# Row tiles by way of memory, and three finishing steps on GpSimd, in a four-layer graph attention kernel

### Which function is being tuned?

```python
# layer 2 (layer 3 the same with slope 0.01)
Wh = h @ W
e = (Wh @ a1)[:, None] + (Wh @ a2)[None, :]
e = leaky_relu(e, negative_slope=0.2)
scores = where(adj > 0, e, -9e15)
h_prime = softmax(scores, axis=1) @ Wh
x = layernorm(x + elu(h_prime))
# layer 4
agg = einsum('ji,jd->id', adj, x)
x = layernorm(x + relu(agg @ U.T / adj.sum(axis=0)[:, None]))
```

### What does the change do?

For stripes 8 to 23 SyncE stores `row_cols` (the stripe's two row terms, 16 values of 4 bytes a partition) to a scratch in memory and loads it back to all partitions as the two row tiles. The four matmuls and four copies of these stripes go. The row maxima run 13 tiles ahead, not 9. GpSimd does the normalising product and the two weight products of every stripe but the last. Some tiles go from VectorE's score to ScalarE's: in layer 1's last stripe ScalarE has 40, not 16, and in the first stripes of layers 2 and 3 it has all of the last eight, not four. The list of VectorE's tiles in the middle stripes keeps its 23 entries, some one or two places earlier. ScalarE's parts of the finishing move by up to two tiles.

```diff
-AHEAD = 9
+AHEAD = 13
+EARLY_CHUNKS = 57
-MAX_TILES = (2, 5, 7, 10, 13, 15, 19, 21, 24, 26, 31, 34, 37, 40, 43, 46, 49, 52, 55, 58, 60, 61, 63)
+MAX_TILES = (2, 5, 7, 10, 13, 15, 19, 21, 24, 26, 31, 34, 36, 39, 42, 45, 47, 50, 53, 55, 58, 61, 63)
 # by_relu
-        if L == 0 and s == NS - 1:
-            return u % 4 == 0
-        if L == 0 and u >= TS // 2:
+        if L == 0 and s < NS - 1 and u >= TS // 2:
             return u % 2 == 0
         if L > 0 and s == 0 and u >= 5 * SB:
-            return u % 2 == 0
+            return u % 2 == 0 or u >= SPLIT
...
+    def rows_by_dma(S):
+        return S >= NS
 # SyncE
+            def rows_from_columns(S):
+                v, n = version(S, True), rows_before(S)
+                sp.wait_ge(prep_done, v + 1)
+                if n > 0:
+                    sp.wait_ge(s1_in, 16 * n)
+                    sp.wait_ge(r2_in, 16 * n)
+                sp.dma_start(row_dram[n % 2, :, :].rearrange("q (b p) -> p q b", p=P), row_cols[:, :, :],
+                             allow_slow_non_contiguous=True).then_inc(row_stored, 16)
+                sp.wait_ge(row_stored, 16 * (n + 1))
+                sp.wait_ge(relu_score, relus_to[TS * (S - 1) - 1])
+                sp.wait_ge(max_score, maxes_to[TS * (S - 1) + SPLIT - 1])
+                sp.dma_start(rows[:, S % 2, 0, :], row_dram[n % 2, 1:2, :].to_broadcast([P, W])).then_inc(s1_in, 16)
+                sp.dma_start(rows[:, v % 2, 1, :], row_dram[n % 2, 0:1, :].to_broadcast([P, W])).then_inc(r2_in, 16)
...
                 sp.dma_start(chunk(g).rearrange("p b w -> p (b w)"), mask_dram[at, :, :])\
                   .then_inc(chunk_in[slot_of[g]], 16)
+                if (g - SLOTS) % SB == SB - 2 and NS <= (g - SLOTS) // SB + 1 < NS * LAYERS:
+                    rows_from_columns((g - SLOTS) // SB + 1)
 # GpSimd, power
+                pool.tensor_tensor(xs, acc_sb[:, :, 0:F], e_small[:, 5, :].unsqueeze(2).to_broadcast([P, SB, F]), ALU.mult)\
+                    .then_inc(x_done, 1)
+                if L < LAYERS - 1:
+                    pool.wait_ge(x_done, S + 1)
+                    for i, to in enumerate((e_x, e_o)):
+                        by = wa_rows[:, L + 1, i, :].unsqueeze(1).to_broadcast([P, SB, F])
+                        pool.tensor_tensor(to[:, :, :], xs, by, ALU.mult).then_inc(x_times[i], 1)
 # ScalarE, relu; VectorE's score waits for both loads in the same way
-                if jb < 4:
+                if jb < 4 and rows_by_dma(S):
+                    act.wait_ge(s1_in, 16 * (rows_before(S) + 1))
+                elif jb < 4:
                     act.wait_ge(fill_copied, fill_no[("s1", S, 1)] + 1)
 # VectorE, finish_rows
-                if i == 7:
+                if i == 7 and S == NS * LAYERS - 1:
...
-                    if i == 8:
-                        dve.wait_ge(x_done, S + 1)
-                        then(dve.tensor_tensor(ex, xs, wide_rows(L + 1, 0, SB), ALU.mult))
                     if i == 9:
+                        dve.wait_ge(x_times[0], S + 1)
                         then(dve.tensor_reduce(s_col[:, (L + 1) % 2, blocks], ex, AX_X, ALU.add))
-                    if i == 10:
-                        then(dve.tensor_tensor(o, xs, wide_rows(L + 1, 1, SB), ALU.mult))
 # VectorE, finish_at for layers 2 and 3
-                return (6, 7, 9, 12, 14, 15, 20, 23, 25, 26, 28, 30)
+                return (8, 9, 11, 13, 15, 16, 20, 23, 25, 26, 28, 30)
 # TensorE and ScalarE, for the row tiles of every stripe from 8 on
-                            if L > 0 and u in LATE_R2_AT:
-                                r2_fill(version(S), LATE_R2_AT.index(u))
...
-                            if u in s1_at:
-                                s1_fill(S + 1, s1_at.index(u))
-                            if u in r2_at:
-                                r2_fill(version(S + 1, True), r2_at.index(u))
+                            if not rows_by_dma(S + 1) and u in S1_AT0:
+                                s1_fill(S + 1, S1_AT0.index(u))
+                            if not rows_by_dma(S + 1) and u in R2_AT0:
+                                r2_fill(version(S + 1, True), R2_AT0.index(u))
```

More of the change, by code:

```diff
@@ L103, in version_of, with turn_at @@
         return version(k // TS, k % TS < split_of(k // TS))
-    TURN_AT = (1, 3)
+    def turn_at(L, s):
+        return (1, 3) if L == 0 or s == NS - 1 else (1, 4)
     def early_turn_at(S):
@@ L115, in build @@
     S1_AT0, R2_AT0 = (58, 59), (60, 61)
-    S1_AT, R2_AT = (59, 60), (61, 62)
-    LATE_R2_AT = (49, 51)
     HSUM_AT = 40
@@ L120, in build, with rows_before @@
     COLUMNS_AT = 31
+    LAST_FIRST = 54
     LAST_TROW_AT = {33: 0, 35: 1, 36: 2}
-    ELU_AT, SQUARE_AT = 9, 17
+    ELU_AT, SQUARE_AT = (9, 11, 11), (17, 17, 17)
+    def rows_by_dma(S):
+        return S >= NS
+    def rows_before(S):
+        return max(0, S - NS)
     def trow_at(u):
@@ L140, in build @@
             for u in range(TS):
-                if S > 0 and u in TURN_AT:
-                    count_fill(("turn", S - 1, TURN_AT.index(u)))
+                if S > 0 and u in turn_at(L, s):
+                    count_fill(("turn", S - 1, turn_at(L, s).index(u)))
                 if s == NS - 1 and L < LAYERS - 1 and trow_at(u):
@@ L151, in build @@
                         count_fill(("parts", version(S)))
-                    if L > 0 and u in LATE_R2_AT:
-                        count_fill(("r2", version(S), LATE_R2_AT.index(u)))
                 if S < NS * LAYERS - 1:
-                    s1_at, r2_at = (S1_AT0, R2_AT0) if S < NS - 1 else (S1_AT, R2_AT)
                     if u == PARTS_AT:
                         count_fill(("parts", version(S + 1, True)))
-                    if u in s1_at:
-                        count_fill(("s1", S + 1, s1_at.index(u)))
-                    if u in r2_at:
-                        count_fill(("r2", version(S + 1, True), r2_at.index(u)))
+                    if not rows_by_dma(S + 1) and u in S1_AT0:
+                        count_fill(("s1", S + 1, S1_AT0.index(u)))
+                    if not rows_by_dma(S + 1) and u in R2_AT0:
+                        count_fill(("r2", version(S + 1, True), R2_AT0.index(u)))
                 if two_part(S) and u in early_turn_at(S):
@@ L172, in row_maxima_at @@
                 return []
-            if u >= TS - AHEAD:
-                return [(S + 2, u - TS + AHEAD)]
+            if u > LAST_FIRST:
+                return [(S + 2, n) for n in range(AHEAD) if LAST_FIRST + 1 + n * (TS - LAST_FIRST - 1) // AHEAD == u]
             return [(S + 1, n) for n in range(SPLIT) if 6 + n * 7 // 8 == u]
@@ L188, in row_maxima_at @@
             return [(S + 1, u + AHEAD)]
-        first = [(S + 1, n) for n in range(AHEAD, 53)] + [(S, n) for n in range(SPLIT, TS)]
-        jobs = first + [(S + 1, n) for n in range(53, TS)]
+        first = [(S + 1, n) for n in range(AHEAD, EARLY_CHUNKS)] + [(S, n) for n in range(SPLIT, TS)]
+        jobs = first + [(S + 1, n) for n in range(EARLY_CHUNKS, TS)]
         return [job for i, job in enumerate(jobs) if i * (TS - AHEAD) // len(jobs) == u]
@@ L208, in build @@
         mask_dram = nc.dram_tensor("mask_bytes", [CH, P, SB * W], I8, kind="Internal")
+        row_dram = nc.dram_tensor("row_scratch", [2, 2, W], F32, kind="Internal")
         adj_chunks = adj.rearrange("(s b p) (c w) -> s c p b w", p=P, b=SB, w=W)
@@ L354, in build @@
         x_done = sem("x_done")
+        x_times = [sem(f"x_times{i}") for i in range(2)]
         st_done = sem("st_done")
@@ L359, in build @@
         x_summed = sem("x_summed")
+        row_stored = sem("row_stored")
+        s1_in = sem("s1_in")
+        r2_in = sem("r2_in")
         parts_done = sem("parts_done")
@@ L473, in power @@
                 pool.tensor_tensor(e_small[:, 5, :], e_small[:, 4, :], half[:, :], ALU.pow).then_inc(pow_done, 1)
+                if S == NS * LAYERS - 1:
+                    return
+                L, s = S // NS, S % NS
+                xs = x_cur[:, SB * s:SB * s + SB, :]
+                pool.wait_ge(pow_done, S + 1)
+                pool.tensor_tensor(xs, acc_sb[:, :, 0:F], e_small[:, 5, :].unsqueeze(2).to_broadcast([P, SB, F]), ALU.mult)\
[5 more added lines that the diff above has]
+                        pool.tensor_tensor(to[:, :, :], xs, by, ALU.mult).then_inc(x_times[i], 1)
             def x_to_sums(L, c):
@@ L649, in _ @@
                         k = TS * S + u
+                        lag = 1 if L == 0 or s == NS - 1 else 2
                         expo(k)
@@ L659, in _ @@
                         if S > 0:
-                            if u - 1 in TURN_AT and not two_part(S - 1):
-                                copy_turned("turn", S - 1, TURN_AT.index(u - 1))
-                            if u == ELU_AT:
+                            if u - lag in turn_at(L, s) and not two_part(S - 1):
+                                copy_turned("turn", S - 1, turn_at(L, s).index(u - lag))
+                            if u == ELU_AT[L]:
```

(39 more changed lines are left out.)

### What did one profiled run look like?

The page is one execution under the profiler, slowest core; times in us unless marked ns, Lnnn a source line. Parts: engine busy times, 40 slices in busy tenths (PEclk is TensorE's granted clock), DMA queues, the critical chain, the costliest instruction groups (busy, mean ns, idle before and its releaser), DMA issues.

```text
span 3493.0 us, 86458 instructions
## 1 busy us (share of the span) xinstructions
PE 3272.3 (94%) x36772; PEld 1453.8 (42%) x36772; DVE 3118.4 (89%) x4924; ACT 2969.7 (85%) x2990; POOL 410.1 (12%) x414
## 2 busy tenths in 40 slices
PE   3899999999999898999999999899999999998998
PEld 2333333333333333444444443334444444444776
DVE  6989898898987999999999997999999999978887
ACT  1898778787887668999999999898999999987876
POOL 2001010010110431000000002510000000000233
PEclk8899999999999999999999999999999999999999
DMA  9998787787873111112112221111222222223763
GB/s 146 134 206 127 116 122 119 111 121 115 123 116 98 50 62 62 69 68 77 71 72 74 74 74 71 63 63 62 74 74 74 74 74 74 74 74 110 262 256 97
DMA packets 118083, 347.46 MB, mean 99 GB/s; under 512 B 15296, under 2 KB 84928, under 8 KB 84928
## 3 DMA queue, kind: packets, MB, share of 16 engines
q0 software_dynamic: 67584, 67.12, 21.0%
q1 hardware_dynamic: 45984, 270.62, 20.9%
q10 hardware_dynamic: 4128, 4.19, 0.6%
HBM read 474.02 MB, written 69.21 MB: 156 GB/s over the span
## 4 chain that ended last, share of the span: by engine, by line
PE 41%; issue 21%; ACT 19%; DVE 16%; POOL 2%; SPq 0%; DMA 0%; DVEq 0%; ACTq 0%; POOLq 0%
PE banks L1234 15%; ACT prob L633 14%; PE banks L1221 9%; DVE scrap L796 7%; PE banks L1242 5%; PE banks L1329 5%; ACT banks L622 4%; DVE banks L876 4%; PE banks L1209 3%; POOL e_small L529 1%; ACT rows L545 1%; PE banks L1155 1%; PE banks L1196 1%; DVE adj_f L1033 0%; PE banks L1117 0%
## 5 line engine op out<-in xcount | busy, mean ns | idle before, releaser
L796 DVE CUSTOM_DVE_ANT_0 scrap<-t_row,ring 128x1024 int8<-128x1024 f32 x1536 | 1824.0, 1226 | 12.1 <-ACT t_row L637 3.9
L1234 PE MATMUL banks<-prob,h_mem 128*64 128x512 f32 x6144 | 1625.8, 609 | 48.3 <-ACT prob L633 26.3
L633 ACT ACTIVATE prob<-banks,at_col 128x1024 f32<-128x1024 f32 x912 | 1014.2, 1112 | 156.5 <-PE banks L1221 151.2
L1221 PEld LDWEIGHTS banks<-big_diag,ring 128*64 128x64 fp8e4 x24576 | 762.8, 110 | 714.6 <-issue 446.3
L1221 PE MATMUL banks<-big_diag,ring 128*64 128x128 bf16 x24576 | 974.6, 222 | 73.3 <-DVE banks L876 72.7
L876 DVE SCALAR_TENSOR_TENSOR banks<-rows,nb_col 128x1024 f32<-128x1024 f32 x624 | 806.7, 1297 | 263.6 <-ACT prob L633 207.1
L622 ACT ACTIVATE banks<-rows,tb_col 128x1024 f32<-128x1024 f32 x912 | 1019.5, 1118 | 9.7
L633 ACT ACTIVATE prob<-banks,t_col 128x1024 f32<-128x1024 f32 x624 | 692.1, 1109 | 87.4 <-PE banks L1221 87.0
L1209 PEld LDWEIGHTS banks<-rows_sb,sel 3*128 3x128 bf16 x1824 | 85.5, 91 | 748.0 <-ACT banks L622 518.8
L1234 PEld LDWEIGHTS banks<-prob,h_mem 128*64 128x64 f32 x6144 | 308.0, 136 | 186.0 <-ACT prob L633 128.3
L1209 PE MATMUL banks<-rows_sb,sel 3*128 3x512 bf16 x1824 | 355.1, 386 | 5.3 <-ACT banks L622 4.2
(11 more groups left out here) (176 smaller groups left out, 986.2 us busy)
## 6 DMA issues: line engine op xcount, KB each, us to landing
ring<-mask_bytes SPq DMA_DIRECT2D x192, 1024.0 KB, 4.8
ring<-in_adj POOLq DMA_DIRECT2D x128, 512.0 KB, 12.4
mask_bytes<-ring SPq DMA_DIRECT2D x64, 1024.0 KB, 4.6
out_x<-x_cur SPq DMA_DIRECT2D x8, 256.0 KB, 3.7
prob<-in_L_gnn_a SPq DMA_DIRECT2D x6, 0.2 KB, 6.7
prob<-in_L_gnn_W SPq DMA_DIRECT2D x3, 16.0 KB, 6.6
h_mem<-in_L_gnn_entity_embs ACTq DMA_DIRECT2D x1, 0.2 KB, 13.4
x_cur<-in_x ACTq DMA_DIRECT2D x1, 0.2 KB, 24.8
```

The costliest lines, as they stand in the source:

```text
L633: act.activation(prob[:, k % PROBS, :], z(k), ACT.Exp, bias=shift[:, lp, jb:jb + 1]).then_inc(exp_done, 1)
L796: dve.tensor_tensor_reduce(scrap[:, no % 2, :], t_row[:, W * c:W * c + W], chunk(g)[:, b, :], 1.0, -3.0e38, ALU.subtract, ALU.max, part_ma ...
L1221: last = pe.matmul(into[F * i:F * i + F, P * b:P * b + P], edges8(g)[:, b, at:at + F], big_diag[:, :], start=False, stop=False, skip_group ...
L1234: last = pe.matmul(banks[F * h:F * h + F, 6, :], x_aug[:, jb, :], prob[:, k % PROBS, BANK * h:BANK * h + BANK], start=fresh, stop=False, s ...
```

### How fast was the old version?

| | before |
|---|---|
| time, median of 3 | 3494.2 us |
| profiled execution: its own time, its span | 3494.83 us, 3493.0 us |
| TensorE busy | 3272.3 us, 94% |
| VectorE busy | 3118.4 us, 89% |
| ScalarE busy | 2969.7 us, 85% |
| GpSimd busy | 410.1 us, 12% |
| chain that ended last | TensorE 41%, issue 21%, ScalarE 19%, VectorE 16% |

### Did it help?

Run time went up by 1.8%.

| | before | after |
|---|---|---|
| time, median of 4 runs each | 3495.53 us | 3556.93 us |
| profiled span | 3493.0 us | 3557.5 us |
| ratio, with 95% interval | | 1.0176 [1.0156, 1.0196] |

A forecast was written before the change was run, and what follows sets the result against it. ScalarE and TensorE were taken to share the limit in the steady stripes of layers 2 and 3. Gains of 30 us there and 11 us at layer 1's end and the first stripes sum to 41 us: 3453 us, range 3420 to 3490.

The forecast's parts named there:

- The sum of the gain: Whole kernel: 30 us from middle stripes and 11 us from layer 1's last and two first stripes, 41 us in all.
- The step that failed first: Stripe boundaries: store and reads may fill 12 to 18 us against 15 us; only a risk, chance of slower 0.14.
- The price of being late: Stripe boundaries: rows 4 us late at each of 15 cancel the gain and stall all engines, about 3515 us.
- The second step: Finishing: three VectorE steps of 0.68 to 0.71 us go to idle GpSimd, about 2 us a stripe, off the limit.
- The middle stripes: Layers 2 and 3: row copies and matmuls gone, 2.4 us for each of 15 stripes, 36 us, discounted to 30.
- Layer 1's last stripe: End of layer 1: 24 scores go from VectorE to ScalarE and TensorE, gaining about 5 us.
- The first stripes of layers 2 and 3: Start of each layer: four scores go from VectorE to ScalarE and TensorE, gaining 3 us each.

### Why was the prediction wrong?

The forecast was 3453 us; the change measured 3556.9, against 3495.5 before. The sum of the gain was near, and two costs that it held at nothing took it all and 61 us more.

**The main cause is the store of the row terms in 4-byte pieces, once a stripe.** With 15 of its 16 stores left out, the changed kernel took 3475.1 us in place of 3556.9: the stores cost 81.8 us (about 79, as the kernel before was 3 us faster beside that run). With the three finishing steps on VectorE as well, leaving them out brought 71.5 us. The store alone takes 13.6 us at the boundary shown by the trace (issued 1901.87, loads released 1915.44), the loads 5.3 more, and ScalarE wanted the rows 14.4 us after the store's issue. At 12 of the 16 boundaries ScalarE waits 3.5 to 5.8 us for the row tiles. At the one shown it waits 4.45 us, and TensorE, by then idle since 1917.5, restarts at 1922.0 on a granted clock of 0.50, 1.2 GHz, and is back at 1.00, 2.4 GHz, only at 1927. The stripe that ends there takes 121.4 us against 114.7 with one store, 6.7 us more, which is more than the wait alone. As an estimate, TensorE's stop of 4.6 us and the 4.9 us that it then works at half its clock, half of them lost, come to 7.0 us. That the size of the pieces is what makes the store slow is a reading of the trace and was not tried by itself: stores of 1 MB in large pieces land in 4.7 us in the same kernel, and this one of 8 KB takes 10.5 to 13.7.

**The step that failed first: that the row terms might come late stood in the sum at nothing, as a risk with a small chance.** Store and loads, one after the other, were put at 12 to 18 us, the need at 15 us, and a slower kernel at a chance of 0.14. The prediction had named the path, and had two rows to price it: a 1 MB load at 4.8 us and a tiny strided one at 6.7. The store has 2048 pieces where the tiny one had 64, and it and the loads run one after the other behind a 1 MB load; the measured chain is 18.9 us. The upper end was too low by one microsecond, and it was treated as the unlikely end. The price of being late was nearer: 4 us late at each of 15 boundaries was put at about 3515 us, some 60 us above the forecast. Measured, the rows are 3.5 to 5.8 us late at 12 boundaries and it costs 71 to 82 us; at each of the 12 TensorE's granted clock falls to 0.50 for 3.4 to 6.8 us. The Trainium skill, DMA: Bandwidth & Descriptors, section Rules for kernel authors, says that a transfer with a strided last dimension becomes one descriptor for each element; the trace agrees, with 48832 packets under 512 B against 15296, about 2096 more for each of the 16 stripes.

**The second step: three VectorE steps of 0.69 us go to GpSimd at no cost, since GpSimd is idle over 95% of the time.** Moving them alone made the kernel 24.3 us slower (3516.8 us against 3492.5); undoing them in the changed kernel brought 39.2 us (about 36, each counted from the kernel before that ran beside it), and 28.9 with the stores, and so the stalls, gone. VectorE gives up 2.07 us of its own work a stripe, but in layer 1 two row maxima then take 2.29 us each in place of 1.22 and a mask conversion 1.53 in place of 0.69, together 3.0 us more. In the whole kernel 35 of 1536 row maxima take over 2 us, and none where the steps are on VectorE. VectorE loses 0.9 us on the exchange, and a stripe of layer 1 grows by 2.2 us; that it is more than 0.9 since the loss falls in one spot, just ahead of scores that TensorE waits for, is a reading and not shown. Idle time of an engine was read as free capacity, without asking what it shares. The Trainium skill, SBUF — State Buffer, section Who interferes with whom, states that a VectorE instruction with two inputs in SBUF contends with a GpSimd instruction that reads SBUF, that the one which comes second is blocked for the whole of the first, and that a reduction does not contend. The trace agrees: GpSimd's products end at 745.62 and 747.85, and the two row maxima end at 746.71 and 748.93, each about 1.1 us after a product, while a reduction beside GpSimd's additions kept its 0.67 us and three of four row maxima there took 1.33.

**What was near: the gain, in part by luck.** It was summed to 41 us; with one store and the steps on VectorE the kernel is 46.6 us faster than before (3446.3 against 3492.9). Its parts were off in both directions and made up for each other. The middle stripes were counted at 2 us each and gave 3.75 us in layer 2 and 4.0 in layer 3. A likely reason is that the copies had also held back VectorE's scores (36.4 us of waits, gone with them); what the moved tiles give there was not measured apart. Layer 1's last stripe was counted at 5 us and gave 10.1 (167.3 to 157.2). The first stripes of layers 2 and 3 were counted at 3 us each and are longer, by 1.7 and 1.9 us (137.6 to 139.3, 134.0 to 136.0). Which of the moved tiles, the longer lead of the row maxima or the boundary's new order does that was not tried.

**What stays open.** The kernel with one store loads the row terms of the first stripe stored for all later ones, so it computes something else, and part of the 46.6 us rests on that; whether a store that reaches the same memory in fewer, larger pieces, or one made some tiles earlier, keeps the whole gain was not tried. The size of GpSimd's cost in each layer is seen (2.2 us a stripe in layer 1, 0.9 in layer 2 with one store, 0.2 in layer 3), and that it grows when the row copies are gone is measured (in layer 2 from 0.3 to 0.9 us); why it does is open.

### What carries over to other kernels?

A small result that goes out to memory and back is not priced by its bytes: 8 KB in pieces of 4 bytes took 13.6 us here until its completion, where a store of 1 MB in large pieces took 4.7. Add store, completion and load end to end, compare the sum with the time from the producer's last step to the consumer's first, and where the estimate takes in the time that there is, as 12 to 18 us took in 15 here, count the miss as likely and at more than its length: here a wait of 4.5 us made the stripe 6.7 us longer. And before work goes to an idle engine, look in the trace for places where that engine already runs beside the busy one, and compare the busy one's durations there.

### What did the runs show of the hardware?

- A store of 2048 pieces of 4 bytes completes long after its packets. At the boundary shown, 2192 packets are recorded from 1903 to 1907 us, those of the store among them, and none from 1907 to 1915; the completion comes at 1915.4. With the loads issued behind the store without waiting, the recorded traffic was 12 to 25 GB/s from 1880 to 1886 us and up to 297 after, and the loads landed at 14.4 us in the median, in place of 7.0 without a store. So in this kernel the store also holds up loads that do not wait for it.
- The store is quicker where the chunk load ahead of it was issued earlier: at 2291.3 us, 4.6 us after its chunk load, it took 10.6 us; at 1901.9, 0.4 us after it, 13.6. Fourteen of the 16 were issued 0.4 us after it and took 12.5 to 13.7 us.
- TensorE's granted clock fell at a stop of 4.6 us: with the engine idle from 1917.5 to 1922.0, it was 0.53 in the microsecond from 1920, 0.50 in the next five, 0.56 in the one from 1926 and 1.00 from 1927. It fell at 12 boundaries, with stops of 3.7 to 5.7 us. With 15 stores left out it was 1.00 over the whole stretch from 1660 to 1860 us, 0.97 with them.
- GpSimd's products of 128x512 in fp32 took 1.06 to 2.26 us, VectorE's 0.69.
